# Eighty TensorE products of zeros left out at four entries of a four-layer network on eight cores

## The chip, the cores and the metric

The kernel runs on all eight cores of one Trainium2 chip, as one program with other data on each core. The input has four batch entries of 512 tokens by 128 features, two cores work on each entry, and no core waits for another. The metric is device time in microseconds of the slowest core.

A core has TensorE (PE; its weight loads are shown apart as PEld), VectorE (DVE), ScalarE (ACT), GpSimd (POOL) and the queue of SyncE (SP), which issues the transfers. Each engine runs its own list of instructions in order; semaphores tie the lists together.

## The reference

Four layers work one after the other on the residual `x`, each as block, attention, block; a block adds half of its result, an attention all of it:

```python
x = x + 0.5 * _L0_ffn_ref(_layernorm(x, axis=-1), ...)      # token mixture
x = x + _L0_attn_ref(_layernorm(x, axis=-1), ...)           # relative positions
x = x + 0.5 * _L0_ffn_ref(...)                              # the same mixture again
...                                                         # L1: GELU experts, rotary attention, GELU experts
...                                                         # L2: routed experts, linear attention, routed experts
...                                                         # L3: SwiGLU experts, distance attention, SwiGLU experts
```

Every block and every attention begins with a layer norm over the 128 features. The token mixture of layer 0 mixes each token with the one before it and computes

```python
r = jax.nn.sigmoid(jnp.einsum('btc,dc->btd', xr, W_r))
k_act = jnp.square(jax.nn.relu(jnp.einsum('btc,dc->btd', xk, W_k)))
out = r * jnp.einsum('btc,dc->btd', k_act, W_v)
```

The rotary, linear and distance attentions begin with products of the normalized input with their weights (queries, keys, values; in the linear one also a gate). The products of zeros that this document is about enter no output.

## The kernel before, in words

Each stage of the network is a class (`MixFfn`, `GeluMoe`, `RotaryAttention`, `RoutedMoe`, `LinearAttention`, `SwigluMoe`, `DistanceAttention`) with one method for each engine; `layer` calls the methods of a layer's three stages in their order, so each engine's list is written out by hand, stage after stage. A layer ends in a point at which all engines meet. The token axis of 512 is cut into `TB` = 4 tiles of 128 tokens.

Every stage begins in the same way. `Norm.dve` computes mean and variance of the four tiles on VectorE (L200, L203, L205), GpSimd raises the variance to the power -1/2 (L219), VectorE normalizes the tiles (L210) and signals after each half, that is two tiles. `Turn.pe` transposes them on TensorE (L242) half by half, each after its signal, and `Turn.act` copies the result out of PSUM to SBUF (L253, L255). The products of the stage then read it.

Between the end of the stage before and the first half of the norm TensorE has no work. There `Turn.pe` issues `busy` products of zeros: `keep_busy` (L158) multiplies a 128x128 tile of zeros with a 128x512 one, writes the result to PSUM bank 6, and nobody reads it; the transposes overwrite it. They wait for nothing, and stand in TensorE's list ahead of the wait for the norm. All entries of a stage have 20 of them but the first stage of layers 1 to 3, which has `ENTERING` = 10, and the first mixture and the relative attention, which have none. Some stages also end with `LEAVING` = 4, and the linear attention has 4 and 2 in its middle (L2341, L2343).

Lines that the prediction names: in the second mixture the k projection is L348, the gate's L351, the value's L356, the last add on VectorE L340. In the rotary attention L1875 is a product for the bias and L1885 the projections of queries and keys. In the linear attention L2312 projects values and gate, and L2191 on VectorE is the first maximum of the softmax over queries and keys; its output norm begins with L200 again. In the distance attention L2012, L2013, L2016 and L2017 project queries, keys and values, and L2021 sums.

Of the kernel before, what the change touches and what calls it, by code (L numbers as in the profile page):

```python
# [66 lines left out]
def after(eng, sem, value):  # L67

    if value > 0:
        eng.wait_ge(sem, value)  # L70


def product(pe, out, w, x, start=True, stop=True, rest=None):


    (wh, wl), (xh, xl) = w, x
    pe.matmul(out, wh, xh, start=start, stop=False)  # L77
    pe.matmul(out, wl, xh, start=False, stop=False)  # L78
    if rest is not None:
        pe.wait_ge(rest, 1)  # L80
    return pe.matmul(out, wh, xl, start=False, stop=stop)  # L81
# [6 lines left out]
class Machine:  # L88
# [69 lines left out]
    def keep_busy(self, pe, bank, n):  # L158

        for _ in range(n):  # L160
            pe.matmul(bank[:, :], self.idle[:, 0:P], self.idle[:, :], start=True, stop=True)  # L161
# [60 lines left out]
class Turn:  # L222
# [11 lines left out]
    def pe(self, eng, busy=0):  # L234
        m = self.m
        m.keep_busy(eng, m.bank[6], busy)
        for b in range(self.halves):
            eng.wait_ge(m.ln_norm, self.norm.first + b + 1)

            after(eng, m.ln_out, self.first + b - 1)  # L240
            for q in range(HALF):
                last = eng.transpose(self.bank(b)[:, q * P:q * P + P], self.norm.dst[:, HALF * b + q, :],  # L242
                                     m.mat("ident"))
            last.then_inc(m.ln_turned, 1)
# [51 lines left out]
class MixFfn:  # L296
# [46 lines left out]

    def pe(self, eng):
        m, s = self.m, self.s
        self.turn.pe(eng, 20 * self.call)
        eng.wait_ge(s.mixed, 1)
        eng.matmul(m.bank[0][:, :], m.mat("Wk"), self.mix[:, 1, :], start=True, stop=True).then_inc(s.k_ready, 1)  # L348
        eng.wait_ge(s.mixed, 2)
        for q in range(TB):  # L350
            last = eng.matmul(m.bank[2][:, q * P:q * P + P], self.mix[:, 0, q * P:q * P + P], m.mat("Wr"), start=True,  # L351
                              stop=True)
        last.then_inc(s.rz_ready, 1)
        eng.wait_ge(s.act, 1)
        for q in range(TB):
            last = eng.matmul(m.bank[4][:, q * P:q * P + P], self.act_k[:, q * P:q * P + P], m.mat("Wv"), start=True,  # L356
                              stop=True)
        last.then_inc(s.v_ready, 1)
        m.keep_busy(eng, m.bank[6], LEAVING * self.call)
# [1428 lines left out]
class RotaryAttention:  # L1788
# [82 lines left out]

    def pe(self, eng):
        m, s = self.m, self.s
        self.turn.pe(eng, 20)
        eng.matmul(m.bank[4][:, 0:P], m.row("ones"), m.row("l1_bo"), start=True, stop=True).then_inc(s.bo_ready, 1)  # L1875
        self.turn.wait(eng)
        for i in range(2 * self.PAIRS):
            pair, part = i // 2, i % 2
            if part == 0:
                eng.wait_ge(s.w_in, 16 * (pair + 1))  # L1880

            after(eng, s.half, i - 1)
            for j in range(2):
                at = (2 * part + j) * P
                last = eng.matmul(m.bank[2 * part + j][:, :], self.w[:, pair, at:at + P], m.xt[:, :], start=True,  # L1885
                                  stop=True)
            last.then_inc(s.both_ready, 1)
        eng.wait_ge(s.vconst, 64)
        for i in range(2 * TB):
            t, at = i // 2, i % 2 * 512  # L1890
            after(eng, s.v_out, i - 1)
            eng.matmul(m.bank[5 + i % 2][:, :], m.xt[:, t * P:t * P + P], self.wv[:, at:at + 512], start=True,
                       stop=True).then_inc(s.v_ready, 1)

        eng.wait_ge(s.rope, 2 * self.PAIRS)
        eng.wait_ge(s.bo_added, 1)
        eng.wait_ge(s.v_out, 2 * TB)
        self.core.pe(eng)
# [6 lines left out]
class DistanceAttention:  # L1905
# [101 lines left out]

    def pe(self, eng):
        m, s, r = self.m, self.s, self.m.small
        self.turn.pe(eng, 20)  # L2010
        self.turn.wait(eng)
        eng.matmul(m.bank[0][:, :], m.mat("pq"), m.xt[:, :], start=True, stop=True).then_inc(s.q_ready, 1)  # L2012
        eng.matmul(m.bank[2][:, :], m.mat("pk"), m.xt[:, :], start=True, stop=True).then_inc(s.k_ready, 1)  # L2013
# [55 lines left out]
class LinearAttention:  # L2069
# [233 lines left out]

    def pe(self, eng):
        m, s = self.m, self.s
        self.turn.pe(eng, 20)
        self.turn.wait(eng)
        for t in range(TB):
            if t >= 2:
# [221 lines left out]
def layer(m, n, stages, consts, out):  # L2531
# [4 lines left out]
    with m.nc.Block() as block:  # L2536
# [38 lines left out]
        @block.tensor  # L2575
        def _(pe):
            if consts:
                consts.wait(pe)
            else:
                pe.wait_ge(m.cleared, n)  # L2580
            for st in stages:
                st.pe(pe)
# [172 lines left out]
```

## Time and profile before

| what | value |
|---|---|
| median of 3 runs | 891.51 us (890.75 to 898.3) |
| profiled execution, slowest core | 891.22 us |
| its span, first to last instruction | 889.3 us (core 7) |
| spans of the eight cores | 877.9 to 889.3 us |
| mean granted clock of TensorE | 0.908 to 0.922 of full |
| PE busy, core 7 | 776.5 us (87%), 4693 products |
| PEld busy | 548.8 us (62%) |
| DVE busy | 557.1 us (63%) |
| ACT busy | 442.2 us (50%) |
| POOL busy | 241.8 us (27%) |

A busy PE is not a PE at its peak: products are pipelined and a record is longer than the distance to the next. The 188 products of zeros are counted as busy too. The granted clock is a share of 2.4 GHz; in this profile it takes the levels 1.00 and 0.50, and a value between them is a mean over a stretch that holds both. In the rows below a time is in microseconds from the span's start; in a timeline row it is followed by the length of the group, the engine, the line, what is written and read, the number of records, and in brackets how long the engine had been idle and what released it. In a row of stretches the two times are the stretch, then come its length, the busy time of each engine with its number of instructions, the granted clock, the share of the DMA engines and GB/s.

### The profile page before, as it was taken

The numbers are of one execution on the slowest core, as the hardware profiler recorded it, in microseconds if no ns is written. First come the engines' busy times: TensorE is split into PE (matmuls) and PEld (weight loads), VectorE is DVE, ScalarE is ACT, GpSimd is POOL, SyncE is SP. The second block draws the span as 40 slices with busy tenths as digits, with TensorE's granted clock in tenths as the row PEclk, the third lists the DMA queues.
The fourth block names the chain that finished last, engine by engine and source line by source line (L and its number), as shares of the span: only waits on it lengthen the run. The fifth ranks groups of instructions, "written<-read, shape, count | busy, mean of one in ns | idle before, by whom it ended". The sixth has DMA issues, their size and how long they took to land. (4 is left out here: it accounts for less than half of the span.)

```text
span 889.3 us, 13987 instructions; the slowest of 8 cores (877.9 to 889.3 us)
## 1 busy us (share of the span) xinstructions
PE 776.5 (87%) x4693; PEld 548.8 (62%) x4693; DVE 557.1 (63%) x1421; ACT 442.2 (50%) x1031; POOL 241.8 (27%) x289
## 2 busy tenths in 40 slices
PE   4879989885999999987988999787789978987978
PEld 2436656564885356666875775466557747853767
DVE  4456666663546776644447786563768857755954
ACT  2457777423761066636748662422467503216942
POOL 1000000002323644462328860131496400000000
PEclk9765886697999999998999999979799998997999
DMA  4466999604234000010123210300303021110001
GB/s 144 165 213 235 282 317 309 184 1 145 86 105 157 0 1 2 1 53 26 43 55 132 70 56 0 110 1 2 116 18 90 18 72 35 57 29 1 2 2 36
DMA packets 32105, 75.00 MB, mean 84 GB/s; under 512 B 5009, under 2 KB 16289, under 8 KB 29730
## 3 DMA queue, kind: packets, MB, share of 16 engines
q1 hardware_dynamic: 32034, 74.10, 26.5%
q8 instruction: 39, 0.64, 0.3%
q14 instruction: 32, 0.26, 0.1%
HBM read 52.98 MB, written 21.10 MB: 83 GB/s over the span
## 5 line engine op out<-in xcount | busy, mean ns | idle before, releaser
L77 PE MATMUL bank<-parts 128*128 128x512 f32 (+1 forms) x346 | 144.1, 416 | 22.7 <-ACT arena L621 8.8
L1294 ACT ACTIVATE arena<-arena,small 128x512 f32<-128x512 f32 (+3 forms) x160 | 104.6, 655 | 65.6 <-DVE small L1281 65.3
L81 PE MATMUL bank<-parts 128*128 128x512 f32 (+1 forms) x346 | 136.7, 395 | 0.1
L78 PE MATMUL bank<-parts 128*128 128x512 f32 (+1 forms) x346 | 136.2, 394 | 0.0
L219 POOL TENSOR_TENSOR rstd<-var,mhalf 128x4 f32<-128x4 f32 (+1 forms) x15 | 14.5, 969 | 390.5 <-DVE var L205 390.5
L1281 DVE CUSTOM_DVE_ANT_0 arena<-bank,arena 128x512 f32<-128x512 f32 (+3 forms) x128 | 74.5, 584 | 55.3 <-PE bank L1268 43.2
L1326 PE MATMUL bank<-mats,arena 128*128 128x128 f32 x544 | 98.7, 317 | 2.2 <-issue 0.9
L77 PEld LDWEIGHTS bank<-parts 128*128 128x128 f32 x346 | 68.2, 197 | 49.0 <-issue 17.1
L1326 PEld LDWEIGHTS bank<-mats,arena 128*128 128x128 f32 x544 | 66.6, 157 | 39.7 <-issue 28.9
L81 PEld LDWEIGHTS bank<-parts 128*128 128x128 f32 x346 | 68.2, 197 | 15.7 <-DVE parts L488 1.0
L1340 DVE COPY arena<-bank 128x512 f32<-128x512 f32 (+2 forms) x112 | 70.3, 629 | 10.2 <-PE bank L1326 10.1
L78 PEld LDWEIGHTS bank<-parts 128*128 128x128 f32 x346 | 68.3, 197 | 11.3 <-issue 1.0
L1162 ACT ACTIVATE arena<-bank 128x512 f32<-128x512 f32 x68 | 40.8, 600 | 38.5 <-PE bank L81 38.4
L917 POOL TENSOR_TENSOR parts<-arena,parts 128x256 fp32r<-128x256 f32 x68 | 52.8, 781 | 24.0 <-ACT parts L909 24.0
L1360 PE MATMUL bank<-arena 128*32 128x128 f32 (+1 forms) x1088 | 57.1, 311 | 2.4 <-DVE arena L1340 1.5
L1725 PE MATMUL bank<-parts 32*128 32x128 f32 (+3 forms) x128 | 47.6, 468 | 9.8 <-ACT arena L1711 8.0
L621 ACT ACTIVATE arena<-bank,arena 128x512 f32<-128x512 f32 x64 | 42.5, 679 | 27.2 <-PE bank L81 27.1
L472 POOL TENSOR_TENSOR parts<-arena,parts 128x256 fp32r<-128x256 f32 (+1 forms) x32 | 34.5, 1095 | 78.2 <-ACT parts L465 78.2
L1268 PE MATMUL bank<-parts 32*128 32x512 f32 x96 | 47.9, 592 | 6.1 <-DVE parts L1522 4.1
L1711 ACT ACTIVATE arena<-bank 128x128 f32<-128x128 f32 (+3 forms) x112 | 43.5, 439 | 17.6 <-PE bank L1725 16.5
L161 PE MATMUL bank<-idle 128*128 128x512 f32 x188 | 46.9, 399 | 4.1 <-POOLq L2603 4.1
L1360 PEld LDWEIGHTS bank<-arena 128*32 128x32 f32 (+1 forms) x1088 | 41.0, 131 | 14.0 <-issue 10.2
(326 smaller groups left out, 1446.0 us busy)
## 6 DMA issues: line engine op xcount, KB each, us to landing
shift<-arena SPq DMA_DIRECT2D x16, 1280.0 KB, 8.6
arena<-shift SPq DMA_DIRECT2D x16, 1024.0 KB, 11.0
arena<-in_l_w SPq DMA_DIRECT2D x68, 192.0 KB, 3.5
arena<-in_l_w SPq DMA_DIRECT2D x16, 514.0 KB, 4.9
arena<-in_l_w SPq DMA_DIRECT2D x9, 384.0 KB, 3.4
arena<-in_l_qk SPq DMA_DIRECT2D x8, 258.0 KB, 2.7
stacks<-in_stacks SPq DMA_DIRECT2D x1, 1280.0 KB
arena<-in_l_w SPq DMA_DIRECT2D x9, 128.0 KB, 2.1
```

The source lines that it names most:

```text
L77: pe.matmul(out, wh, xh, start=start, stop=False)
L78: pe.matmul(out, wl, xh, start=False, stop=False)
L81: return pe.matmul(out, wh, xl, start=False, stop=stop)
L161: pe.matmul(bank[:, :], self.idle[:, 0:P], self.idle[:, :], start=True, stop=True)
L917: eng.tensor_tensor(self.wl[:, k, :], self.both(p), self.wh[:, k, :].bitcast(F32), ALU.subtract).then_inc(self.s.w_split, 1)
L1268: eng.matmul(self.banks[i % len(self.banks)][:, 0:self.width(i)], self.q(self.head(group, lane), q), self.k(self.head(group, lane), q), st ...
L1281: eng.tensor_tensor_reduce(self.slot(self.sc, i), self.banks[i % len(self.banks)][:, 0:self.width(i)], self.extra(n, q), self.factor(n), 3 ...
L1294: eng.activation(sc, sc, ACT.Exp, scale=-1.0, bias=self.at(self.stats, i), accum_out=self.sum_of(i)).then_inc(s.exp, 1)
L1326: last = eng.transpose(bank[:, k * P:k * P + P], sc[:, k * P:k * P + P], self.m.mat("ident"))
L1340: eng.tensor_copy(dst, src).then_inc(s.copied_dve, 1)
L1360: ins = eng.matmul(self.bank_of(j)[self.rows(n), q * P:q * P + P], self.v(n, k), pt[:, k * P:k * P + P], start=first and k == 0, stop=last ...
L1725: eng.matmul(out, queries[:, first:first + P], keys[:, key:key + at.stop - at.start], start=True, stop=True).then_inc(self.s.pos_ready, 1)
```

## The change

At four of the entries `Turn.pe` is called without its count, so `keep_busy` issues nothing there: the second mixture of layer 0 (`20 * self.call` was 0 for the first mixture and 20 for the second), the rotary, the distance and the linear attention. The other entries keep theirs.

```diff
@@ MixFfn.pe
-        self.turn.pe(eng, 20 * self.call)
+        self.turn.pe(eng)
@@ RotaryAttention.pe
-        self.turn.pe(eng, 20)
+        self.turn.pe(eng)
@@ DistanceAttention.pe
-        self.turn.pe(eng, 20)
+        self.turn.pe(eng)
@@ LinearAttention.pe
-        self.turn.pe(eng, 20)
+        self.turn.pe(eng)
```

TensorE's list at the entry of the second mixture, between the output projection of the relative attention (L1395) and the mixture's k projection (L348); a row with - is only in the kernel before:

```order
 L1390 MATMUL bank<-rows 128x128 x4
 L1395 MATMUL bank<-mats,arena 128x128 x4
-L161 MATMUL bank<-idle 128x512 x20
 L242 MATMUL bank<-mats,xn 128x128 x4
 L348 MATMUL bank<-arena,mats 128x512
```

The transposes (L242) follow the block before directly. TensorE's list at the entry of the distance attention, between the last expert's products (L780) and the query projection (L2012):

```order
 L81 MATMUL bank<-parts 128x512
 L780 MATMUL bank<-arena 128x128 x16
-L161 MATMUL bank<-idle 128x512 x20
 L242 MATMUL bank<-mats,xn 128x128 x4
 L2012 MATMUL bank<-xt,mats 128x512
```

It is the same here, and at the other two entries; no other row of any engine differs.

## Rows read from the trace of the kernel before

**Rows 1.** Spans by core: span, mean granted clock of TensorE.
```profile
core 7: 889.3 us, clock 0.909
```

**Rows 2.** Costliest groups on the page, core 7: busy, mean ns | idle before.
```profile
L161 PE MATMUL bank<-idle 128*128 128x512 f32 x188 | 46.9, 399 | 4.1 <-POOLq L2603 4.1
```

**Rows 3.** Timeline, core 7, second mixture: start, us, instruction, [idle before].
```profile
189.72 4.82 PE L161 MATMUL bank<-idle 128*128 128x512 f32 x20
...
190.72 0.87 DVE L200 BATCH_NORM_STATS2 stats<-x 128x6 f32<-128x128 f32 x4
...
193.33 1.12 DVE L210 TENSOR_SCALAR xn<-x,mv,rstd 128x128 f32<-128x128 f32 x4 [1.12 <-POOL rstd L219]
...
194.37 0.60 PE L242 MATMUL bank<-mats,xn 128*128 128x128 f32 x4
...
197.28 1.13 PE L348 MATMUL bank<-arena,mats 128*128 128x512 f32 x2 [2.31 <-DVE arena L329]
...
202.74 0.69 DVE L340 SCALAR_TENSOR_TENSOR x<-arena,x 128x512 f32<-128x512 f32 x1
```

**Rows 4.** Stretches, core 7: busy PE, PEld, DVE, ACT, POOL; clock; DMA.
```profile
194.30:197.70 3.40, 1.09 (x6) 0.65 (x5) 2.47 (x8) 0.66 (x2) 0.00 (x0) 1.00 0.00 0
...
198.40:201.80 3.40, 3.40 (x18) 3.29 (x17) 0.69 (x1) 1.20 (x2) 0.00 (x0) 0.50 0.02 5
```

**Rows 5.** Timeline, core 6, second mixture.
```profile
185.97 0.87 DVE L200 BATCH_NORM_STATS2 stats<-x 128x6 f32<-128x128 f32 x4
...
197.06 0.69 DVE L340 SCALAR_TENSOR_TENSOR x<-arena,x 128x512 f32<-128x512 f32 x1
```

**Rows 6.** Timeline, core 2, second mixture.
```profile
193.50 2.08 PE L348 MATMUL bank<-arena,mats 128*128 128x512 f32 x2 [2.31 <-DVE arena L329]
```

**Rows 7.** Timeline, core 0, second mixture.
```profile
183.53 6.73 PE L161 MATMUL bank<-idle 128*128 128x512 f32 x20
```

**Rows 8.** Timeline, core 7, rotary attention.
```profile
270.47 4.82 PE L161 MATMUL bank<-idle 128*128 128x512 f32 x20
...
275.18 0.20 PEld L242 LDWEIGHTS bank<-mats,xn 128*128 128x128 f32 x2 [0.31 <-DVE xn L210]
...
276.61 6.89 PE L1885 MATMUL bank<-xt,arena 128*128 128x512 f32 x15
```

**Rows 9.** Timeline, core 7, linear attention; last row its output norm.
```profile
557.42 0.87 DVE L200 BATCH_NORM_STATS2 stats<-x 128x6 f32<-128x128 f32 x4
...
571.72 0.69 DVE L2191 TENSOR_REDUCE gate<-bank 128x32 f32<-128x512 f32 x1 [0.84 <-PE bank L2334]
...
621.97 0.89 DVE L200 BATCH_NORM_STATS2 stats<-bank 128x6 f32<-128x128 f32 x4 [3.94 <-PE bank L2388]
```

**Rows 10.** Timeline, core 0, linear attention; last row its output norm.
```profile
549.83 0.87 DVE L200 BATCH_NORM_STATS2 stats<-x 128x6 f32<-128x128 f32 x4
...
565.75 0.69 DVE L2191 TENSOR_REDUCE gate<-bank 128x32 f32<-128x512 f32 x1 [0.83 <-PE bank L2334]
...
614.47 0.89 DVE L200 BATCH_NORM_STATS2 stats<-bank 128x6 f32<-128x128 f32 x4 [3.95 <-PE bank L2388]
```

**Rows 11.** Stretches, core 0, linear attention.
```profile
559.00:562.00 3.00, 3.00 (x5) 0.89 (x3) 1.20 (x5) 1.32 (x4) 0.00 (x0) 0.50 0.72 252
```

**Rows 12.** Timeline, core 7, distance attention.
```profile
787.28 0.20 PEld L242 LDWEIGHTS bank<-mats,xn 128*128 128x128 f32 x2 [0.32 <-DVE xn L210]
...
788.71 1.12 PE L2012 MATMUL bank<-xt,mats 128*128 128x512 f32 x2 [0.47 <-ACT xt L253]
```

**Rows 13.** Stretches, core 7, distance attention.
```profile
790.70:795.30 4.60, 4.59 (x20) 2.48 (x20) 1.66 (x4) 2.60 (x8) 0.00 (x0) 1.00 0.00 0
```

**Rows 14.** Stretches, core 7, entry of the second routed block.
```profile
626.50:628.40 1.90, 0.01 (x1) 0.00 (x0) 1.83 (x3) 0.00 (x0) 1.31 (x2) 1.00 0.00 0
...
628.60:631.60 3.00, 0.00 (x0) 0.00 (x0) 1.81 (x12) 0.00 (x0) 1.01 (x1) 0.50 0.19 55
...
631.70:638.60 6.90, 6.03 (x20) 4.75 (x21) 3.44 (x6) 3.69 (x8) 0.00 (x0) 0.50 0.96 321
```

## The prediction

> **What bounds the kernel now.** I read the views in this order: spans by core, the page's costliest groups, then around each of the four places the timeline of TensorE and VectorE, the table of stretches with its granted clock, and last the same places on other cores. The eight cores do not wait for each other, so the time is that of the slowest, core 7 [rows 1]; 1.9 us lie around its span of 889.3 us in the profiled execution of 891.22 us, which is 0.3 us under the median of the runs shown (891.51 us). The products of zeros are 188 and 46.9 us of TensorE's busy time [rows 2]; 80 of them go.
>
> At each place TensorE has finished a block, VectorE and GpSimd compute a layer norm, and TensorE can do nothing until the first half is normalized. In the second mixture the twenty products take 4.82 us, from 189.72 to 194.54; the norm's statistics start at 190.72, its last step at 193.33, the transposes at 194.37 [rows 3]. The rotary attention shows the same twenty in 4.82 us, ahead of transposes that VectorE releases [rows 8], and the distance attention the same transposes [rows 12]. So the products are not on the chain by their work: the norm is. What they change is TensorE's clock. In the distance attention, for one, it is granted 1.00 (2.4 GHz) in the dense products behind them [rows 13].
>
> That an idle engine is dropped to 0.50 (1.2 GHz) this trace shows. After the twenty of the second mixture the engine is busy for 1.09 of 3.40 us, and the next 3.40 us run at 0.50 [rows 4]. At the entry of the second routed block, where the norm outlasts the twenty, the engine is busy for 0.01 us from 626.5 to 628.4 and not at all from 628.6 to 631.6; the clock is 1.00 over the first stretch and 0.50 over the second, and still 0.50 over the first 6.9 us of the work that follows [rows 14].
>
> **The change part by part.** Each edit takes twenty products of 4.8 us together off TensorE's queue. No other engine has an instruction more or less, and no wait is added.
>
> The work itself is worth almost nothing. In the rotary attention the first weight load of the transposes starts at 275.18, after 0.31 us in which that side was idle and waited for VectorE [rows 8]; the distance attention shows 0.32 us alike [rows 12]. In the mixture they start 1.04 us after the norm's last step began (193.33 to 194.37), with the twenty still ahead of them [rows 3]; where VectorE alone decides, this is less, by about 0.2 us at most. Gain: 0.15 us, once.
>
> The cover of the clock goes, and this is the term that counts. Without the twenty, TensorE is idle from the end of the block before to the transposes, about as long as from the first product of zeros to them now: 4.65 us in the mixture (189.72 to 194.37) [rows 3] and 4.71 in the rotary attention (270.47 to 275.18) [rows 8], and much the same in the other two, which have the same norm. That is near the 5.1 us of [rows 14] and far more than the 2.3 idle us that were enough in [rows 4], so I expect the clock to fall in all four. It rises only after work has run again for some time. I take about 3.5 us of product work at half speed behind the first transposes, between no such work (the clock rises at once) and the 6.9 us of [rows 14].
>
> - Second mixture. Core 7 already runs one stretch at 0.50 there. From the statistics to the last add it needs 12.02 us (190.72 to 202.74) [rows 3], core 6, whose clock does not fall, 11.09 us (185.97 to 197.06) [rows 5]: one stretch costs 0.93. The clock will now be low one stretch earlier, over the k projection, which takes 1.13 us at full clock [rows 3] and 2.08 at half [rows 6]: +0.95, less 0.15. **+0.8 us**, bounds -0.15 and +1.9 (both costs, for a core that had none).
> - Rotary. After the transposes there is 0.5 us of waiting, then the projections run back to back: 6.89 us for fifteen records [rows 8]. Of these, 3.5 us at half speed lose 1.75, the transposes and the bias product another 0.25. **+2.0 us**, bounds 0 and +3.5 (half of 6.9).
> - Linear. Here a core has run the experiment. On core 0 the clock is at 0.50 over 559 to 562 [rows 11]; from the norm's statistics to the first maximum VectorE needs 15.92 us (549.83 to 565.75) [rows 10], on core 7 at full clock 14.30 (557.42 to 571.72) [rows 9]: +1.6. But to the output norm core 0 needs 64.64 us (549.83 to 614.47) and core 7 64.55 (557.42 to 621.97): nearly all of it is swallowed by what follows, or offset by another fall that core 7 takes later. I take half, **+0.8 us**, bounds 0 and +1.9 (all of it and slower transposes).
> - Distance. q, k and v projections, then products for the sums: TensorE is busy 4.59 of 4.60 us up to 795.3 [rows 13], and the projections start at 788.71 [rows 12]. As in the rotary, **+2.0 us**, bounds 0 and +3.5.
>
> Sum: 0.8 + 2.0 + 0.8 + 2.0 = 5.6 us. Against the profiled execution 891.2 + 5.6 = 896.8 us; against the median 897.1. I say 897.0 us. The other products of zeros stay and cover nothing here: they stand at other entries.
>
> A rule of the Trainium skill (TensorE: Matmul & The Clock Gate, section Terms) prices a throttled engine at the throttled time times the share of pulses withheld. For core 0 in the linear attention that would be half of some 6 us, about 3 us; the rows show 1.6 us at the first maximum and 0.1 at the output norm, since much of the low time passed while TensorE waited. By the rule the sum would be higher, and it is a rival below.
>
> **Rivals.**
> 1. *Every low microsecond is paid, and the low stretch is long.* If at each place the clock stays low for 6.9 us of work, as in [rows 14], half of it is lost: 3.45 x 4 = 13.8 us, 905.0 us. For it: at [rows 14] TensorE was busy for 6.03 of the 6.90 us, and projections here are as dense. Against: that gap had nothing ahead of it for 5.1 us and DMA was loading weights there; in the linear attention most of the loss came back. It is the skill's rule just named, taken at its word. Chance 0.19.
> 2. *The clock does not fall*, or falls and rises before the projections. For it: the gap alone is shorter than in [rows 14], and the transposes lie inside it. Then only 0.15 us change: 891.3 us. Against: [rows 4]. Chance 0.12.
> 3. *Faster, because the twenty are in the way.* On core 0, in the mixture, they take 6.73 us [rows 7] where core 7 needs 4.82 at full clock, so the clock must have been low for the first part of them: the transposes stand 1.9 us longer behind them. If this were so at all four places on the core that sets the time, and the clock rose in time for the projections, 4 x 1.9 = 7.6 us would be gained: 883.9 us; with a luckier slowest core a little less. It decides only where the clock is at 0.50 as the twenty begin; on core 7 the twenty take 4.82 us in the mixture and the rotary attention [rows 3, 8]. Chance 0.06.
> That the products are not really gone is excluded: the order of instructions shows them missing at the four places and nowhere else.
>
> What none of these holds is the luck of later falls. On core 7 the clock falls at other places too, and each such stretch costs about 1 us [rows 3, 5]; a shift by some microseconds moves which of them fall on dense work. I give this 3 us to both sides.
>
> **How the numbers follow.** Forecast 0.63, rival 1 0.19, rival 2 0.12, rival 3 0.06. The forecast's own range is 893 to 901. The range for all is 891 to 904: it takes in rival 2, most of rival 1, and leaves out rival 3 and the long end, together under 0.2. Within 1% (8.9 us, about what a measurement of this kernel can tell from no change) means 882.6 to 900.4 us. Slower by more takes most of rival 1 (0.15) and the forecast's upper end (0.08): 0.23. Faster by more needs rival 3 with luck: 0.04. Within: 0.73.
>
> **What would show it.** In the trace after, the granted clock is 0.50 when the transposes of the four places run, and for some 3.5 us of the projections behind them; the k projection of the mixture takes 2.08 us instead of 1.13 on core 7. In the rotary attention the first projections take about twice the 0.46 us a record (6.89 us for fifteen) [rows 8] that they take now. The stages grow by 0.8, 2.0, 0.8 and 2.0 us, and all before 189.7 us is unchanged. The forecast is wrong if the clock reads 1.00 there (rival 2), if the low stretches run on past 5 us of work (rival 1), or if one of the unchanged stages moves by more than all four together.

## The result: about 0.8 to 1.2% slower

| what | before | after |
|---|---|---|
| median, 20 runs each | 891.68 us (887.82 to 914.36) | 898.59 us (894.62 to 965.77) |
| profiled execution, slowest core | 891.22 us | 895.58 us |
| PE busy, slowest core | 776.5 us, 4693 products | 768.4 us, 4613 products |

The ratio of the times is 1.0082, 95% interval 1.0063 to 1.0102: 7.3 us more on 891.68, where the forecast was 897.0. On another chip, where the kernel before had a median of 903.35 us, the changed kernel was timed again, ten times, and the ratio was 1.0120 [1.0087, 1.0154]. In some executions a group of cores runs at a lower clock than the others and the time is some per cent longer; every ratio here leaves those out, so it can differ a little from the quotient of the medians. So the loss is real, and it lies about at the 1% that parts "within" from "slower".

Spans and granted clock after, the fastest, the slowest and core 7, against [rows 1]:

```profile
core 0: 881.6 us, clock 0.909
core 1: 893.7 us, clock 0.893
...
core 7: 890.6 us, clock 0.891
```

The clock was 0.908 to 0.922 and is 0.891 to 0.909. The products of zeros on core 1, against the 188 of [rows 2] (duration ns min/median/max, then first and last start):

```profile
L161 PE MATMUL bank<-idle x108: 387/390/776, 197.1 to 859.8; 128*128 128x512 f32 x108
```

A single core's span is a poor witness, since it holds the luck of everything ahead. I cut each core's span at the first norm statistics (L200) of each stage instead and took the mean over eight cores, once for the length and once for the time in it at clock 0.50:

| stage | length before | after | change | at 0.50 before | after |
|---|---|---|---|---|---|
| second mixture (edit) | 13.70 | 13.95 | +0.25 | 3.4 | 9.7 |
| GELU block 1 | 65.50 | 66.01 | +0.51 | 9.8 | 11.9 |
| rotary (edit) | 122.17 | 124.56 | +2.39 | 0.0 | 7.3 |
| GELU block 2 | 66.17 | 67.14 | +0.97 | 6.8 | 11.1 |
| routed block 1 | 97.24 | 97.34 | +0.10 | 0.0 | 0.0 |
| linear (edit) | 70.45 | 70.11 | -0.34 | 17.5 | 24.7 |
| routed block 2 | 100.74 | 100.29 | -0.45 | 9.8 | 7.3 |
| SwiGLU block 1 | 55.65 | 56.00 | +0.35 | 8.5 | 7.7 |
| distance (edit) | 67.55 | 71.85 | +4.30 | 11.5 | 25.2 |
| SwiGLU block 2 | 39.32 | 38.15 | -1.17 | 6.3 | 3.9 |

The changes add up to +6.9 us, near the 7.3 of the ratio. What comes ahead of the second mixture took 185.20 us before and 182.76 after; nothing there is changed, so that difference is of the execution and is left out of the sum (with it the sum would be +4.5). The sum still holds luck of the same kind, the 1.17 us of SwiGLU block 2 for one, so the agreement to 0.4 us is closer than such a sum can promise. The four edited stages alone give +6.6 us.

The four entries now look as follows on core 1, the slowest (timelines of TensorE, with VectorE's statistics ahead of them where the distance to them matters). Second mixture, against [rows 3]:

```profile
188.78 1.20 PE L242 MATMUL bank<-mats,xn 128*128 128x128 f32 x4 [4.04 <-DVE xn L210]
192.24 2.07 PE L348 MATMUL bank<-arena,mats 128*128 128x512 f32 x2 [2.25 <-DVE arena L329]
```

TensorE is idle for 4.04 us, the transposes take 1.20 us instead of 0.60, and the k projection 2.07 instead of 1.13. Rotary, against [rows 8]:

```profile
266.91 0.87 DVE L200 BATCH_NORM_STATS2 stats<-x 128x6 f32<-128x128 f32 x4
...
270.18 1.20 PE L242 MATMUL bank<-mats,xn 128*128 128x128 f32 x4 [4.47 <-DVE xn L210]
271.31 0.79 PE L1875 MATMUL bank<-rows 1*128 1x128 f32 x2
272.03 10.26 PE L1885 MATMUL bank<-xt,arena 128*128 128x512 f32 x19
```

Nineteen projections in 10.26 us, 0.54 a record in place of 0.46 on the mean, so a part of them runs at half speed. The transposes start 3.27 us behind the statistics, exactly as before (the first weight load in [rows 8] stands at 275.18, the statistics of core 7 at 271.91): the norm decided then and decides now. Distance, against [rows 12]:

```profile
783.40 0.87 DVE L200 BATCH_NORM_STATS2 stats<-x 128x6 f32<-128x128 f32 x4
...
786.67 1.20 PE L242 MATMUL bank<-mats,xn 128*128 128x128 f32 x4 [4.47 <-DVE xn L210]
788.35 2.07 PE L2012 MATMUL bank<-xt,mats 128*128 128x512 f32 x2 [0.47 <-ACT xt L253]
...
797.84 1.89 PE L2021 MATMUL bank<-arena,mask 128*16 128x512 f32 x2
799.66 0.37 PE L2023 MATMUL bank<-mats,small 128*1 128x128 f32 x1
799.83 0.42 PE L2024 MATMUL bank<-mats,small 128*1 128x128 f32 x1
```

The same place before, core 7:

```profile
784.02 0.87 DVE L200 BATCH_NORM_STATS2 stats<-x 128x6 f32<-128x128 f32 x4
...
793.95 1.03 PE L2021 MATMUL bank<-arena,mask 128*16 128x512 f32 x2
794.91 0.27 PE L2023 MATMUL bank<-mats,small 128*1 128x128 f32 x1
795.02 0.27 PE L2024 MATMUL bank<-mats,small 128*1 128x128 f32 x1
```

From the statistics to L2024 it was 11.0 us (795.02 - 784.02) and is 16.4 (799.83 - 783.40). The stretches of core 1 after, with their clock (columns as in [rows 4]), are these; the first lies in the rotary attention, the others in the distance attention:

```profile
268.30:275.10 6.80, 4.92 (x10) 2.58 (x11) 1.90 (x6) 2.05 (x3) 1.01 (x1) 0.50 0.77 235
...
787.20:793.90 6.70, 6.23 (x12) 2.84 (x12) 3.95 (x6) 2.45 (x6) 0.00 (x0) 0.50 0.23 68
793.90:807.60 13.70, 10.80 (x30) 5.76 (x30) 3.15 (x19) 1.50 (x7) 0.54 (x1) 0.50 0.00 1
817.90:824.70 6.80, 6.01 (x24) 3.98 (x20) 5.43 (x15) 5.03 (x14) 0.00 (x0) 0.50 0.00 0
```

Against them, the low stretches of the distance attention before, core 7:

```profile
799.20:802.50 3.30, 3.30 (x8) 1.91 (x8) 0.74 (x3) 0.57 (x2) 0.00 (x0) 0.50 0.00 0
812.90:819.60 6.70, 5.92 (x24) 3.99 (x20) 5.31 (x14) 5.01 (x14) 0.00 (x0) 0.50 0.01 2
```

TensorE was busy for 9.2 us at half clock (3.30 + 5.92) and now is for 23.0 (6.23 + 10.80 + 6.01).

### The profile page after: what moved, and what is told of

It is laid out like the page before. It is cut to its first block and busy times, and to the rows that moved or that the text cites. A ratio compares the mean times of both kernels' runs of the same rounds, so it can differ in the third digit from the quotient of the medians.

```text
span 893.7 us, 13827 instructions; the slowest of 8 cores (881.6 to 893.7 us)
## 1 busy us (share of the span) xinstructions
PE 768.4 (86%) x4613; PEld 537.2 (60%) x4613; DVE 556.1 (62%) x1421; ACT 441.2 (49%) x1031; POOL 241.5 (27%) x289
## 5 line engine op out<-in xcount | busy, mean ns | idle before, releaser
L77 PE MATMUL bank<-parts 128*128 128x512 f32 (+1 forms) x346 | 144.5, 418 | 23.2 <-ACT arena L621 8.8
L1326 PE MATMUL bank<-mats,arena 128*128 128x128 f32 x544 | 94.9, 309 | 1.9 <-ACT arena L1294 1.1
L1326 PEld LDWEIGHTS bank<-mats,arena 128*128 128x128 f32 x544 | 64.1, 153 | 38.7 <-issue 29.2
L78 PEld LDWEIGHTS bank<-parts 128*128 128x128 f32 x346 | 68.5, 198 | 11.2 <-issue 1.0
L472 POOL TENSOR_TENSOR parts<-arena,parts 128x256 fp32r<-128x256 f32 (+1 forms) x32 | 34.5, 1095 | 79.2 <-ACT parts L465 79.2
L1268 PE MATMUL bank<-parts 32*128 32x512 f32 x96 | 45.9, 570 | 5.7 <-DVE parts L1522 4.1
L1711 ACT ACTIVATE arena<-bank 128x128 f32<-128x128 f32 (+3 forms) x112 | 43.4, 437 | 14.5 <-PE bank L1725 13.8
L1360 PEld LDWEIGHTS bank<-arena 128*32 128x32 f32 (+1 forms) x1088 | 40.9, 131 | 13.7 <-issue 10.1
L1016 DVE TENSOR_TENSOR arena<-arena,bank 128x512 f32<-128x512 f32 x64 | 43.7, 683 | 8.0 <-PE bank L1108 8.0
```

Of the source, the lines that this page charges most:

```text
L1016: eng.tensor_tensor(self.hidden(n), self.a[:, n % self.AHEAD, :], m.bank[5 + n % 2][:, :], ALU.mult).then_inc(s.hid, 1)
L1268: eng.matmul(self.banks[i % len(self.banks)][:, 0:self.width(i)], self.q(self.head(group, lane), q), self.k(self.head(group, lane), q), st ...
L1326: last = eng.transpose(bank[:, k * P:k * P + P], sc[:, k * P:k * P + P], self.m.mat("ident"))
L1360: ins = eng.matmul(self.bank_of(j)[self.rows(n), q * P:q * P + P], self.v(n, k), pt[:, k * P:k * P + P], start=first and k == 0, stop=last ...
```

## The experiments

They ran in three groups, each against runs of the kernel before on the same chip. Stage lengths are cut as in the table above. In many of these executions the clock of some cores also stood at a third level, 0.81, for a time (the last section shows it); a stage of a core in which it did is not used below unless that is said.

### One place at a time

```diff
 # only_distance: L2010 alone (only_rotary: L1874, only_linear: L2306)
-        self.turn.pe(eng, 20)
+        self.turn.pe(eng)
 # only_mixture: L346 alone
-        self.turn.pe(eng, 20 * self.call)
+        self.turn.pe(eng)
```

> The twenty products of zeros are left out at the entry of the distance attention alone. Theory A (each place costs what its own clock loses): this place carries most of the change. From the norm's statistics of the distance attention to those of the block behind it the cores need 67.0 to 68.5 us in the kernel before and 69.5 to 72.7 us, mean 71.9, with all four left out; so about 71.9 here too, the other stages unchanged, and about +4 us in time (ratio 1.004 to 1.005). Theory B (the stages grow by which later falls of the clock the shifts happen to move, and it is an accident of all four together): the stage stays near 67.6 us and the time within 1 us of before.

> The twenty are left out at the entry of the rotary attention alone. Theory A: its stage grows from 122.2 us on every core to 124.1 to 125.3, mean 124.6, as with all four left out; about +2.4 us in time (ratio 1.002 to 1.003), perhaps 1 us more from the GELU block behind it (66.2 us before, 67.1 with all four out). Theory B: the stage stays near 122.2 us and the time within 1 us of before.

> The twenty are left out at the entry of the linear attention alone. The first maximum on VectorE comes 15.5 to 15.9 us behind the norm's statistics on every core instead of 14.3 to 15.9, but the whole stage stays near 70.4 us (70.1 with all four out): time within 1 us of before (ratio 0.999 to 1.001). The forecast had +0.8 us here. Theory B (a low clock is paid in full wherever work runs): the stage grows by 3 us to 73.5 us.

> The twenty are left out at the entry of the second token mixture alone. From the norm's statistics to the last add the cores need 12.9 to 13.5 us instead of 11.8 to 12.7 (14.5 on one core whose clock was low as the twenty began): +0.3 us in the mean, and perhaps +0.5 us in the GELU block behind it by other phases of the clock. Time within 1 us of before (ratio 0.999 to 1.001). The forecast had +0.8 us. If the stage grew by what a full low stretch costs twice, it would be +1.9 us.

The kernel before had a median of 916.37 us here with a spread from 887.04 to 921.63, so the times tell little: only_distance 909.79 us (the ratio, 1.0159, has an interval from 0.987 to 1.044), only_rotary 926.33, only_linear 917.18, only_mixture 936.19. The stages in the profiles tell more.

- *only_distance*: the distance attention takes 72.0 us (71.7 to 72.7 on eight cores) instead of 67.55, and the rotary 122.17 as before: +4.5, more than twice the forecast of 2.0, from this edit alone.
- *only_rotary*: the rotary takes 124.58 us (+2.4), and the GELU block behind it 67.15 instead of 66.17 (+1.0). The two go together: on the core shown below the rotary took 125.2 us and the block behind it 66.1; cores with a rotary of 124.2 to 124.3 had 67.8 to 67.9 behind it. The two kinds differ in when the clock fell: 3.8 to 4.2 us behind the statistics on the first, 1.5 to 1.8 on the others. The distance attention stays at 67.5.
- *only_linear*: six cores had the linear attention undisturbed, 68.3 to 71.1 us, mean 70.2 against 70.45. The first maximum (L2191) stands 15.7 to 15.9 us behind the statistics, as on core 0 before [rows 10], and nothing is left of that at the stage's end.
- *only_mixture*: 14.1 us (13.8 to 14.7) against 13.70: +0.4.

only_rotary, core 1, first the timeline, then the stretch with the low clock:

```profile
262.83 0.87 DVE L200 BATCH_NORM_STATS2 stats<-x 128x6 f32<-128x128 f32 x4
...
266.11 0.95 PE L242 MATMUL bank<-mats,xn 128*128 128x128 f32 x4 [4.47 <-DVE xn L210]
266.99 0.79 PE L1875 MATMUL bank<-rows 1*128 1x128 f32 x2
```

```profile
267.10:273.80 6.70, 6.70 (x9) 2.91 (x10) 2.10 (x3) 1.66 (x2) 0.71 (x1) 0.50 0.54 178
```

TensorE is busy for all of the 6.70 low microseconds. Half of that is 3.35; the stage grew by 3.0 on this core (125.2 - 122.2).

only_distance, core 4, the three low stretches:

```profile
776.30:783.00 6.70, 4.51 (x8) 1.75 (x8) 4.15 (x9) 0.77 (x2) 1.01 (x1) 0.50 0.33 95
786.50:796.60 10.10, 7.20 (x21) 3.18 (x19) 3.15 (x19) 1.62 (x6) 0.54 (x1) 0.50 0.00 1
807.00:817.10 10.10, 9.40 (x49) 6.64 (x53) 8.34 (x22) 7.82 (x20) 0.00 (x0) 0.50 0.01 2
```

Its statistics start at 774.75, so the falls come 1.5, 11.7 and 32.2 us behind them. The removed products stood at the first; the second and the third are new or longer. What follows: the edits act each at its own place, and almost all of the loss comes from two of them, the rotary and the distance attention.

### Other products in the place of the twenty

> At all four entries the twenty products of zeros stay, but each reads 32 rows of the array's operands instead of 128 (the stationary tile is 32x128, the moving one 32x512): the engine's records last as long, a quarter of the rows takes part. Theory A1 (the clock is held by a TensorE that is issuing at all): no fall in the four gaps, the stages are as in the kernel before: rotary 122.2 us, distance 67.5, GELU block behind the rotary 66.2. Theory A2 (the clock is held by how much of the array works): the thin products do not hold it, and the stages are as with all four left out: rotary 124.6, distance 71.9, GELU block 67.1.

```diff
+    def keep_thin(self, pe, bank, n):
+        for _ in range(n):
+            pe.matmul(bank[:, :], self.idle[0:32, 0:P], self.idle[0:32, :], start=True, stop=True)
...
-        self.turn.pe(eng, 20)      # and so at all four entries
+        self.turn.pe(eng, thin=20)
```

Here TensorE's list is as full as before, but each product uses 32 of the 128 rows. (The times on this chip tell little again: the kernel before 933.24 us, from 896.93 to 965.25, quarter_rows 922.0, ten_each 925.31, distance_covered_later 918.08.) If the twenty only had to keep the queue busy, this had to cost nothing. The rotary took 125.0 us (123.8 to 126.7) and the distance attention 71.1 to 77.3 us; the second mixture took 17.5, longer than with no products at all. Core 2 at the rotary entry, timeline (the line numbers are higher by 5 to 6: L166 is the thin product, L248 the transposes), and two stretches:

```profile
265.65 4.86 PE L166 MATMUL bank<-idle 32*128 32x512 f32 x20
270.44 1.00 PE L248 MATMUL bank<-mats,xn 128*128 128x128 f32 x4
```

```profile
266.90:270.50 3.60, 3.60 (x17) 2.62 (x15) 2.40 (x13) 0.00 (x0) 1.01 (x1) 1.00 0.85 258
270.70:277.40 6.70, 6.70 (x13) 3.05 (x12) 2.10 (x3) 2.05 (x3) 0.00 (x0) 0.50 0.75 235
```

TensorE is busy for 3.60 of 3.60 us, and the clock falls all the same. It fell on all eight cores; in the eight profiles that keep twenty full-row products at this entry it fell on none. So a TensorE that is busy by its records did not hold the clock here; what differs between the two cases is the rows in use. In the mixture the clock falls while the thin products run, they take longer and are in the way:

```profile
185.40 6.07 PE L166 MATMUL bank<-idle 32*128 32x512 f32 x20
191.40 1.11 PE L248 MATMUL bank<-mats,xn 128*128 128x128 f32 x4
```

The transposes start right behind them, at 191.40, 5.16 us behind the statistics (at 186.24) where 3.27 suffice.

> At all four entries ten products of zeros stand instead of twenty: 2.4 us of work, then 2.3 us idle before the transposes. Theory A (the idle time decides): 2.3 us idle was sometimes enough for a fall at other places of the kernel before, so a part of the cores falls: rotary between 122.2 and 124.6 us, in the mean nearer 122.2 (about 123), distance between 67.5 and 71.9 (about 69), with cores split into those that fell and those that did not. Theory B (the work of the products matters, not the clock): both stages stay at 122.2 and 67.5 us.

```diff
-        self.turn.pe(eng, 20)      # and so at all four entries
+        self.turn.pe(eng, 10)
```

I had expected half of the cover to save about half of the loss; it did not. Rotary 123.7 to 125.2 us (mean 124.4), distance 70.8 to 72.7 (mean 71.8): within 0.2 us of no products at all. The low time in the rotary was 3.4 or 6.8 us on every core. Only the second mixture was as before, 13.5 to 13.6 us on five cores. Core 0 at the rotary entry:

```profile
268.60 2.56 PE L161 MATMUL bank<-idle 128*128 128x512 f32 x10
273.31 1.20 PE L242 MATMUL bank<-mats,xn 128*128 128x128 f32 x4 [2.15 <-DVE xn L210]
```

The ten end with 2.15 us to go, and the transposes run at half clock again.

> At all four entries ten products of zeros stand as in the run with ten each, but behind a wait for the norm's variance: TensorE is idle for 2.3 us, works for about 2.3 us on zeros, and goes into the transposes. With ten at the front every core fell in the rotary attention (123.7 to 125.2 us, before 122.2). Theory A1 (the idle stretch must be short, wherever the products stand): the longest idle stretch is 2.3 us here as there, so it falls as often: rotary 124.4 us, distance 71.9. Theory A2 (the work on both sides of the idle time counts, here the block before on one side, ten products, transposes and projections on the other): fewer falls: rotary 122.2 to 123 us, distance below 70.

```diff
-    def pe(self, eng, busy=0):
+    def pe(self, eng, busy=0, late=0):
...
+        if late:
+            eng.wait_ge(m.ln_var, self.norm.n + 1)
+            m.keep_busy(eng, m.bank[6], late)
...
-        self.turn.pe(eng, 20)      # and so at all four entries
+        self.turn.pe(eng, late=10)
```

The same ten at the other end of the gap. On cores 2 and 3, whose clock never stood at 0.81 in the rotary, it takes 122.6 us with none of it at 0.50; on cores 0 and 1 none is at 0.50 either, and on the other four 3.4 us, against 7.3 with no products. Core 2, the rotary entry, timeline and then a stretch around it:

```profile
272.17 2.57 PE L161 MATMUL bank<-idle 128*128 128x512 f32 x10 [2.75 <-DVE var L205]
274.57 0.60 PE L245 MATMUL bank<-mats,xn 128*128 128x128 f32 x4
```

```profile
267.00:282.00 15.00, 12.14 (x53) 7.50 (x51) 8.96 (x27) 1.94 (x3) 3.35 (x3) 1.00 0.66 214
```

So at the rotary entry ten products held the clock on four of eight cores when they stood right ahead of the transposes, and on none when they stood right behind the last block (the two ran on different chips). At the second mixture the opposite happened: the clock was low when the ten began, they took twice as long,

```profile
190.78 4.63 PE L161 MATMUL bank<-idle 128*128 128x512 f32 x10 [2.31 <-DVE var L205]
195.22 1.05 PE L245 MATMUL bank<-mats,xn 128*128 128x128 f32 x4
```

and the stage, 15.4 to 16.3 us, was the slowest of all but the thin products'. The kernel as a whole, timed once, took 910.63 us against a median of 903.35 for the kernel before and 914.9 with no products at the four entries on the same chip; the distance attention got 1.6 us of its 4.3 back (70.2), and the linear attention (72.3) was longer than without products. The placement replaces the twenty at the rotary alone.

### The later falls of the distance attention

> The twenty are left out at the entry of the distance attention alone, as in the run before, and products of zeros are put into its later gaps instead: eight before the wait for the scale, four behind each pair of stacked projections. With the entry's twenty out, the stage grew by 4.4 us (67.6 to 72.0), of which about 3 us stood already at the sums' transposes (13.9 us behind the statistics instead of 11.0) and the rest came behind a second and third fall. Theory A (two shares: the projections at low clock, then a fall again because the stage's own work is too thin): the first share stays, the second goes, the stage needs about 70 us, and the first product of the sums' transposes still stands at 13.9 us. Rival (all of it is the entry): the stage stays at 72.0 us.

```diff
-        self.turn.pe(eng, 20)                  # L2010, distance alone
+        self.turn.pe(eng)
...
+        m.keep_busy(eng, m.bank[1], 8)         # ahead of the wait for the sums' result
...
+            if i % 2:                          # behind every second stacked product
+                m.keep_busy(eng, m.bank[1], 4)
```

The entry stays bare, but the gaps behind it are filled. On cores 0 to 5 the stage took 67.7, 67.7, 67.8, 70.1, 73.0 and 71.9 us, mean 69.7, where only_distance has 72.0 (the clock of the other two stood at 0.81 there for a time). Core 0, stretches and then L2024 in the timeline; the statistics are at 779.34:

```profile
781.00:787.60 6.60, 4.52 (x8) 1.76 (x8) 4.16 (x9) 0.77 (x2) 0.92 (x1) 0.50 0.33 96
791.20:797.90 6.70, 6.05 (x18) 3.03 (x17) 2.41 (x16) 0.79 (x4) 0.54 (x1) 0.50 0.00 1
806.00:818.00 12.00, 9.89 (x74) 6.17 (x76) 9.08 (x22) 9.61 (x21) 0.00 (x0) 1.00 0.01 1
```

```profile
793.23 0.42 PE L2024 MATMUL bank<-mats,small 128*1 128x128 f32 x1
```

The first fall is as in only_distance, and L2024 stands 13.9 us behind the statistics (793.23 - 779.34) as it does there: the share of the entry, 2.9 us, is still paid. The third low stretch is gone on cores 0 to 2, and with it about 4 us (72.0 to 67.7); on cores 4 and 5 the clock was low for 23.9 us, little less than the 27.3 without these products, and nothing was gained. These products shorten the stage with the entry covered too: more_cover and more_cover_again (below) have the same ones behind an entry with its twenty, and there the stage takes 66.8 and 65.0 us. So with the later gaps filled the bare entry still costs 2.9 to 4.7 us (69.7 against these two), with them open 4.5. The later products gain 2.3 us behind the bare entry and 0.7 and 2.5 behind the covered one, so how much of the later falls the entry brings about is not settled.

### Two places against four, and more cover

> The twenty are left out at the entries of the second mixture and the linear attention, and kept at the rotary and the distance attention. From the runs with one place alone: mixture +0.4 us, linear between -0.5 and 0; rotary, the GELU block behind it and distance as before (122.2, 66.2, 67.5). Ratio 0.998 to 1.002 on undisturbed cores. If the forecast's own terms were right, +1.6 us (ratio 1.002).

> The change itself beside the other kernels, on the same chip: ratio 1.008 as before, stages rotary 124.6, GELU block behind it 67.1, distance 71.9, mixture 13.9, linear 70.1 us on undisturbed cores.

> The kernel before with more products of zeros in other gaps: 8 behind the transposes of the second mixture and of the linear attention, 10 behind those of the first GELU block, 16 behind the gate products of both GELU blocks, 42 instead of 20 at the second routed block, 20 instead of 10 at the first SwiGLU block, 8 before the scale and 4 behind each pair of stacked projections in the distance attention. Theory A (the clock's falls are paid where dense work follows): the second routed block shortens from 100.7 to about 98 us, the GELU blocks by 1 to 3 us each (65.5 and 66.2 before), the distance attention from 67.5 to about 66; together about 6 to 8 us, ratio 0.991 to 0.994. Rival (products of zeros get in the way of work that is ready, or the falls come elsewhere): within 2 us of the kernel before, or slower.

> The kernel with more products of zeros once more, for its time: its one profile had a mean span of 873.5 us over the cores against 883.7 before. Theory A: ratio 0.985 to 0.990 to the kernel before. Rival (that profile was lucky): ratio over 0.995.

mixture_and_linear_out is the edit at L346 and L2306 and nowhere else: 902.85 us, ratio 1.0009 [0.9981, 1.0037] to the kernel before. Its distance attention takes 68.5 us, 1.0 more than before without an edit of its own, and that of only_linear 68.3 on six cores: the mean of a stage can move by about 1 us with what runs ahead of it. all_four_out_again: 914.9 us, ratio 1.0120 [1.0087, 1.0154], distance 72.0. The difference between these two is the rotary and the distance attention, 1.1% by the ratios: the same finding as in the stages, now in times.

more_cover is the kernel before with more products of zeros, in places that its own trace shows low:

```diff
+        m.keep_busy(eng, m.bank[1], 8 * self.call)          # second mixture, behind the transposes, bank 1
+        m.keep_busy(eng, m.bank[2], 0 if self.call else 10) # GELU block 1, behind the transposes
+        m.keep_busy(eng, m.bank[2], 16)                     # GELU blocks, behind the gate's products
-        self.turn.pe(eng, 20 if self.call else ENTERING)    # SwiGLU block 1, entry
+        self.turn.pe(eng, 20 if self.call else 20)
-        self.turn.pe(eng, 20 if self.call else ENTERING)    # routed block 2, entry
+        self.turn.pe(eng, 42 if self.call else ENTERING)
+        m.keep_busy(eng, m.bank[1], 8)                      # distance, ahead of the wait for the sums
+            if i % 2:
+                m.keep_busy(eng, m.bank[1], 4)              # distance, behind every second product
+        m.keep_busy(eng, m.bank[2], 8)                      # linear, behind the transposes
```

more_cover, among runs that spread widely, had a median of 910.78 us (933.24 before on that chip) and a profiled execution of 882.83 us. Its stages against those before: second mixture 12.69 us (-1.0), GELU 1 63.79 (-1.7), GELU 2 65.66 (-0.5), linear 68.88 (-1.6), second routed 99.44 (-1.3), distance 66.81 (-0.7). Over all stages that is -7.9 us, in the 6 to 8 expected, but not where it was expected: the second routed block was to come down to about 98 us and GELU 2 to gain 1 to 3. more_cover_again, the same kernel timed again: 893.54 us, ratio 0.9889 [0.9819, 0.9960]. It beats the kernel before and, on the same chip, the changed one (914.9). Core 7, the distance attention before and in more_cover_again, from the statistics to the end of the stage:

```profile
784.00:851.00 67.00, 56.13 (x497) 37.11 (x497) 46.79 (x129) 41.80 (x100) 1.54 (x2) 0.92 0.04 11
```

```profile
780.70:844.40 63.70, 58.22 (x521) 39.15 (x521) 46.77 (x129) 41.70 (x100) 1.54 (x2) 1.00 0.04 11
```

24 products more, VectorE and ScalarE with the same work to 0.1 us, and 3.3 us less: besides them the clock of 1.00 in place of 0.92 is the one thing that differs. Here, without a low microsecond, the stage takes 63.7 us; before, with 10 to 14 of them, 67.0 to 68.5, and after, on the seven cores with 24 to 27, 71.7 to 72.7.

## Why the prediction was right, and where its steps missed

**The direction and its cause were right.** The work of the twenty was not on the chain: the transposes stand 3.27 us behind the statistics at rotary and distance before and after. The clock fell at all four places (rival 2, that it does not fall, is out), transposes and first projections run at half speed, and the k projection takes 2.07 us where 2.08 was forecast. Rival 3, faster because the twenty are in the way, held in one place and was small: in the second mixture the transposes stood 3.65 us behind the statistics and now 3.27, on core 0 by more. 7.3 us by the ratio against a sum of 5.6 is close, but three of the four terms were off by a factor of two or more, two too high and one too low, and one that was not in the sum at all counted 1 us. That the errors partly cancel, so that the sum comes near, is luck. The prediction's own sign of being wrong, low stretches past 5 us of work, also came in part: TensorE was busy at half clock for 4.9 to 7.8 us in the rotary attention, and for 15.6 to 23.2 in the distance attention against 9.4 to 13.3 before.

- *Second mixture, forecast +0.8, measured +0.25 (+0.4 alone, +0.4 and +0.5 in two later runs).* The low time rose by 6.3 us and the stage hardly grew. Two things were mis-sized: the transposes now start 0.38 us sooner, not 0.15 or less, and the stretch that was low before [rows 4] is not low any more. On core 7 after, the clock is low up to 9.9 us behind the statistics and full from there; before it was low from 7.7 to 11.1. The last add stands 12.20 us behind the statistics (181.04 to 193.24), against 12.02 [rows 3]. I had added a second fall to the first; there is one, longer and earlier, and its first 3.3 us lie on the wait for the norm.
- *Rotary, forecast +2.0, measured +2.4, and +1.0 in the GELU block behind it.* The first part was about right in size: the projections run at half speed for 3.1 us on core 1 after (272.03 to 275.17) and for 6.1 on core 1 of only_rotary, where I had taken 3.5. The second part failed because the sum has no term for a stage behind an edit; the prediction left later falls to luck, with 3 us to both sides. The block behind took 66.0 to 66.1 us on three cores and 67.7 to 67.9 on the five others, with 13.7 low us there instead of 6.8, and only_rotary repeats this, with nothing else changed. None of the forty cores of the kernel before, only_distance, only_linear, only_mixture and distance_covered_later has this longer fall, so it goes with the edit. It does not need it, though: in mixture_and_linear_out two cores with a rotary of 122.2 us had 67.7 and 13.7 low us behind it. Where the fall in the rotary comes later and the stage takes 3.0 us more, the block behind is as before.
- *Linear, forecast +0.8, measured -0.3 (-0.3, +0.5 and +0.4 in three more profiles, so about nothing).* The early part came as [rows 10] had it: the first maximum 15.5 to 15.9 us behind the statistics. What I left half open, the next fall, decided. After, core 1 has a fall just ahead of the output norm, and core 3 has none:

```profile
616.60:619.80 3.20, 3.20 (x15) 3.20 (x16) 0.00 (x0) 1.81 (x5) 0.00 (x0) 0.50 0.00 0
620.39 0.89 DVE L200 BATCH_NORM_STATS2 stats<-bank 128x6 f32<-128x128 f32 x4 [3.90 <-PE bank L2388]
```

```profile
617.30:620.50 3.20, 3.20 (x22) 2.86 (x21) 1.45 (x9) 1.42 (x5) 0.15 (x1) 1.00 0.00 0
618.75 0.89 DVE L200 BATCH_NORM_STATS2 stats<-bank 128x6 f32<-128x128 f32 x4 [2.37 <-PE bank L2388]
```

  Core 1 needs 64.48 us to its output norm (from 555.91), core 3 61.85 (from 556.90): 2.6 us. Before, seven of eight cores had a fall at that place, after, five have one (core 7's a little later). The three cores without it end the stage in 68.3 us, the five with it in 70.9 to 72.2, and before it was 69.7 to 71.1: in this profile those three make up for the slower entries of all. In mixture_and_linear_out and all_four_out_again the stage took 71.0 and 70.9 us.
- *Distance, forecast +2.0, measured +4.3 (+4.5 alone).* This was the largest miss of the sum. The term rested on 3.5 us of work at half speed and one fall. In the traces the low time at the entry delays L2024 by 2.6 to 2.9 us on some cores (13.6 to 13.9 against 11.0) and by 5.4 on those where it runs on without a break beyond L2024, as on core 1; the fall some 32 us behind the statistics takes up to 2 more. TensorE works 23.0 us at half clock instead of 9.2 on the cores compared above. Half of the difference is 6.9; the stage grew by 5.7 between them (67.0 to 72.7). Rival 1's price of 3.45 a place was nearer than mine here, and too high in the second mixture and the linear attention.

**The price of low time.** The Trainium skill (TensorE: Matmul & The Clock Gate, section Terms) prices a throttled engine at the throttled time times the share withheld. Low time in the four stages rose by 34.5 us (6.3, 7.3, 7.2 and 13.7 in the table), so an estimate by this rule is 17.3 us; they cost 6.6, and the measurement decides. Counted only over time in which TensorE was busy, again as a mean over eight cores, the rise is 21.6 us (1.5, 5.9, 3.7 and 10.6), and half of that, 10.8, is nearer. In each of the four stages this half is more than the cost: 0.7 against 0.25, 2.9 against 2.4, 1.8 against -0.3, 5.3 against 4.3. The prediction explained the small price on core 0 in the linear attention by waiting, and misread its rows there. In its low time TensorE was busy for all but 0.9 us, and half of the 6.0 is 3.0, where the first maximum came 1.6 later:

```profile
556.20:563.10 6.90, 6.00 (x7) 2.33 (x8) 1.51 (x6) 4.22 (x11) 1.09 (x1) 0.51 0.73 212
```

Why the rest does not reach the first maximum is not shown. I took less than the rule; that was right for the sum and wrong for one place.

**The range and the chances.** 898.59 us lies in 891 to 904, and the ratio of 1.0082 in "within". The range was said to take in most of rival 1, but its 905.0 us lies just outside. The second timing, 1.0120, says that the 0.23 for slower was, if anything, low: the cause is that the forecast had its upper end from one fall a place, and the trace before already showed several behind one another in the distance attention.

**What stays open.** Each stage length is from one profiled execution of eight cores. How long the clock stays low at the entry of the distance attention goes with when it falls. In the profile after, on cores 5 to 7, it falls 1.5 to 1.6 us behind the statistics, is low for 6.8 us, and L2024 stands at 13.9; on cores 1 and 2 it falls at 3.8, is low for 20.4 us, and L2024 stands at 16.4; core 0, at 4.0, has three short stretches of 3.4 us and L2024 at 13.6. Why one moment brings the long stretch and another the short ones is not shown. Whether the fall at the entry brings about the one 32 us later, or only moves and lengthens the one that stood 29 us behind the statistics before, was not told apart. SwiGLU block 2, 1.2 us shorter after, has no edit; it took 38.4 to 39.2 us in the four runs with one place each, so its 39.3 before against 38.2 after is within what executions differ by.

## What to carry to other kernels

In this kernel, products of zeros that covered an idle TensorE cost nothing where the clock was full and they ended ahead of the signal that the next work waits for. Taking them out cost at most half of the time that TensorE then worked at half clock. So count the dense work behind the gap, not the gap, and look at every later fall in the stage and the one behind it, since a fall moves as well as comes and goes. Cover has to reach up to that signal: ten products at the front of a 4.7 us gap bought nothing, and the same ten at its end bought nearly all of it, at one entry and on the cores without the third clock level; where the clock was already low as they began, they made it worse. Before taking filler out, look where the clock is still low: there, more of it was worth 1.1% (0.4 to 1.8).

## What was not expected of the hardware

- **Products of 32 rows did not hold the clock.** Twenty of them occupied TensorE for the same time as twenty of 128 rows (4.86 us against 4.82), and the clock fell behind them.
- **A third clock level.** In the profiles of before and after the clock reads 1.00 or 0.50. In most of the experiments' profiles it also stood at 0.81 for a time. all_four_out_again, core 0, in GELU block 1 and in the rotary attention:

```profile
256.10:271.20 15.10, 15.10 (x84) 13.70 (x83) 4.36 (x13) 7.36 (x12) 3.42 (x3) 0.81 0.44 138
292.80:307.90 15.10, 15.10 (x29) 6.30 (x30) 10.11 (x15) 0.00 (x0) 9.52 (x8) 0.81 0.00 1
```

  TensorE is busy throughout both stretches, so the level does not come with idleness here. It comes to cores in pairs: in this profile cores 0 and 1 had it for 91.6 us each, cores 2 and 3 for 61.1, 4 and 5 for 71.4, 6 and 7 for 61.5. The rotary attention of this kernel took 125.6 to 127.9 us with it, and 124.6 without. The Trainium skill (TensorE: Matmul & The Clock Gate, Part 1) describes a current limiter that takes a whole die to 13/16 of the clock, 0.81, once three of its cores run dense products. The level agrees with these rows. The whole die does not: in only_distance cores 0 and 1 had it for 142.5 and 140.4 us and no other core of their die at all. What sets it off is not shown.
- **Filler at the low clock got in the way.** Ten products took 4.63 us in the second mixture of ten_behind_variance and 2.57 at the rotary entry; twenty took 6.73 on core 0 before [rows 7]. The transposes wait behind them.
